# Moving the last subtraction of an FP4 rounding from VectorE to GpSimd

**Profiler page.** One profiled execution on the slowest core, in us unless ns is written; L12 is line 12 of the kernel. 1 busy time (PEld: TensorE's weight loads), 2 busy tenths in 40 slices (PEclk: granted clock), 3 DMA queues, 4 the chain that ended last, 5 costly groups with the idle time before them and its releaser, 6 DMA issues.

```text
span 3093.2 us, 41105 instructions
## 1 busy us (share of the span) xinstructions
PE 2194.1 (71%) x13697; PEld 1380.8 (45%) x13719; DVE 1782.0 (58%) x4656; ACT 1294.1 (42%) x2533; POOL 1079.6 (35%) x1152
## 2 busy tenths in 40 slices
PE   3368988888843885788888886666677776415994
PEld 2246644544432654444444443444434443313662
DVE  4873377777631444454646456787787787331434
ACT  2255544444432332556565654222344444312441
POOL 8842222322256664010000001222233322575563
PEclk9689999999956998899999998777899998557997
DMA  6229300000001112000000006990000001112335
GB/s 186 94 70 189 48 15 10 10 18 10 1 29 41 38 41 91 16 1 14 1 14 1 1 1 99 204 147 1 14 8 15 8 15 39 45 52 60 83 81 190
DMA packets 213972, 154.50 MB, mean 50 GB/s; under 512 B 31523, under 2 KB 189928, under 8 KB 213763
## 3 DMA queue, kind: packets, MB, share of 16 engines
q1 hardware_dynamic: 181696, 103.71, 16.7%
q0 software_dynamic: 15456, 35.36, 3.4%
q10 hardware_dynamic: 16614, 12.80, 1.4%
HBM read 66.14 MB, written 86.45 MB: 49 GB/s over the span
## 4 chain that ended last, share of the span: by engine, by line
PE 40%; DVE 22%; POOL 11%; ACT 9%; issue 6%; DMA 4%; SPq 1%; POOLq 0%; ACTq 0%; DVEq 0%
PE ps L2241 4%; POOL disp L2197 4%; DVE arena L1094 4%; DVE arena L1087 3%; ACT arena L357 3%; PE ps L1511 3%; PE ps L1512 3%; DVE arena L954 3%; POOL arena L1071 2%; PE ps L1980 2%; PE ps L2261 2%; PE ps L804 2%; PE ps L1489 2%; PE ps L797 2%; PE ps L1500 2%
## 5 line engine op out<-in xcount | busy, mean ns | idle before, releaser
L357 ACT ACTIVATE arena<-x_res,shift,rs 128x128 f32<-128x128 f32 x512 | 201.6, 483 | 189.7 <-DVE shift L350 140.2
L339 POOL TENSOR_SCALAR rs<-mv 128x8 f32<-128x8 f32 x32 | 7.8, 245 | 608.5 <-DVE mv L307 608.3
L1094 DVE TENSOR_REDUCE arena<-arena 128x8 f32<-128x512 f32 x256 | 162.8, 677 | 93.4 <-ACT arena L1046 73.6
L1071 POOL TENSOR_TENSOR arena<-arena 128x512 f32<-128x512 f32 x64 | 90.8, 1419 | 329.9 <-DVE arena L1097 329.9
L370 PE MATMUL ps<-cst,arena 128*128 128x128 f32 x448 | 83.0, 343 | 146.6 <-ACT arena L357 111.6
L2050 POOL TENSOR_TENSOR arena<-arena 128x256 f32<-128x256 f32 x128 | 82.2, 662 | 255.5 <-DVE arena L1097 255.5
L2204 POOL DMA_INDIRECT ydst<-arena x136 | 132.1, 972 | 108.8 <-DVE arena L2423 86.5
L961 PE MATMUL ps<-arena 128*32 128x64 f32 x4096 | 110.8, 235 | 74.2 <-POOL arena L2050 70.0
L2197 POOL DMA_INDIRECT disp<-arena x128 | 125.2, 978 | 76.1 <-issue 38.7
L980 PE MATMUL ps<-arena 128*128 128x512 f32 x256 | 143.9, 645 | 11.0 <-DVE arena L1087 11.0
L2432 DVE TENSOR_TENSOR arena<-ps,arena 128x512 f32<-128x512 f32 x68 | 47.0, 692 | 180.2 <-ACT arena L2318 180.2
(11 more groups left out here) (358 smaller groups left out, 6128.3 us busy)
## 6 DMA issues: line engine op xcount, KB each, us to landing
disp<-blank SPq DMA_DIRECT2D x6, 8450.0 KB, 90.3
arena<-disp SPq DMA_DIRECT2D x204, 65.0 KB, 1.9
arena<-ctxT SPq DMA_DIRECT2D x48, 256.0 KB
arena<-ydst SPq DMA_DIRECT2D x32, 256.0 KB, 5.2
arena<-in_upw POOLq DMA_DIRECT2D x9, 512.0 KB, 4.0
arena<-in_dnw POOLq DMA_DIRECT2D x9, 512.0 KB, 4.7
x_res<-in_x SPq DMA_DIRECT2D x16, 256.0 KB, 8.1
arena<-in_ctx SPq DMA_DIRECT2D x16, 256.0 KB, 5.6
```

What stands on the lines that cost most here:

```text
L357: last = act.activation((into or tile_of)(fl, u, t), fl.xs(i, u)[:, t * 128:(t + 1) * 128], ACT.Identity, bias=shift[:, u, t:t + 1], scale ...
L1071: eng.tensor_tensor(p3, p3, reciprocals(u, b).unsqueeze(2).to_broadcast([128, HP, S]), ALU.mult)\
L1094: dve.tensor_reduce(sums(u, b), prob[u][buf].rearrange("p (h k) -> p h k", h=HP), AX, ALU.add).then_inc(bs["sum"], 1)
```

**Timings so far.**

| | us |
|---|---|
| median of 3 executions | 3085.09 |
| lowest, highest | 3084.32, 3091.53 |
| the profiled execution, its own time | 3095.04 |
| span of the profiled execution | 3093.2 |
| stretch 1905 to 2215 us (stage 6): VectorE busy | 242.76 of 310.00 |
| the same stretch: TensorE busy | 187.62 |
| the same stretch: GpSimd busy | 82.92 |
| granted TensorE clock in that stretch | 0.78 |
| GpSimd L339 and L341, from the start of one to the end of the other | 2.06 |
| start of ScalarE L357 for pair Z, in two steps that follow each other | 2057.21, 2135.71 |
| VectorE's subtraction L1756, 128x512 and 128x1408 | 0.68, 1.61 |
| GpSimd's scaling L1775, 128x1408 | 3.24 |

**Computes.**

```python
def fp4_quant_dequant(x):
    xb = x.reshape(shape[:-1] + (shape[-1] // 16, 16))
    scale = jnp.maximum(jnp.max(jnp.abs(xb), axis=-1, keepdims=True) / 6.0, 1e-12)
    idx = jnp.searchsorted(_MID, jnp.abs(xb / scale))
    return (_GRID[idx] * jnp.sign(xb / scale) * scale).reshape(shape)

def _L2_ffn_ref(x, w_gate, w_up, w_down):
    gate = fp4_linear(x, w_gate)
    y = fp4_linear(x, w_up)
    h = jax.nn.silu(gate) * y
    return fp4_linear(h, w_down)

x = x + jnp.tanh(g_ffn[2]) * _L2_ffn_ref(_layernorm(x, axis=-1), ...)
```

**Modification.** VectorE no longer runs the subtraction that ends the rounding. GpSimd runs it in place, for each tile just before its scaling, and waits for it by a semaphore of its own. GpSimd now waits for VectorE's multiply-and-add (L1750), one instruction earlier in VectorE's chain.

```diff
-        QSTEPS = 8
+        QSTEPS = 7
...
             if besides:
                 besides(6)
-            for u in pair:
-                dve.wait_ge(q, q_past + chain(QSTEPS, i, 6, u))
-                dve.tensor_tensor(qa[u][:, 0:n], qa[u][:, 0:n], qb[u][:, 0:n], ALU.subtract).then_inc(q, 1)
...
                         pool.wait_ge(*n5("q%d" % which, chain(QSTEPS, i, QSTEPS - 1, u)))
+                        pool.tensor_tensor(qa[u][:, 0:n], qa[u][:, 0:n], qb[u][:, 0:n], ALU.subtract).then_inc(ln["plus"], 1)
+                        pool.wait_ge(ln["plus"], next_sum())
                         pool.tensor_tensor(blk(dst[u]), blk(qa[u][:, 0:n]),
                                            qsc[u][:, 0:n // QB].unsqueeze(2).to_broadcast([128, n // QB, QB]), ALU.mult)\
                             .then_inc(b5["dq%d" % which], 1)
```

**Forecast.** Stage 6 was taken as one serial chain, 78.5 us a step, where GpSimd's end counts at hidden hand-overs. Three steps of 3.1, four times 0.4, plus 1.5 and 0.6: about +12 us, 3097 us, between 3088 and 3106.

**After the run.** Change in run time: +0.81%.

| | before | after |
|---|---|---|
| median, us | 3086.26 (6 executions) | 3110.73 (6 executions) |
| lowest, highest, us | 3084.32, 3091.53 | 3107.78, 3118.14 |
| ratio, 95% interval | | 1.0081, 1.0067 to 1.0095 |
| span of the profiled execution, us | 3093.2 | 3106.0 |
| stage 6 in that execution, us | 321.07 | 342.94 |

The kernel became slower by 0.81%, about 24.5 us at the medians (the interval is 20.7 to 29.3 us). The two spans differ by 12.8 us only: in the profiled execution of the kernel before, stage 6 began at 1899.0 us, and in that of the changed one at 1888.7 us, before anything had changed. So stage 6 is compared by itself, from the first start of the deviation (L341) to the end of the last addition to x_res; there the change costs 21.87 us.

A forecast was written before the change was run, and what follows sets the result against it.

The forecast's parts named there:

- The direction: Whole kernel: slower by over 0.3%, chance 0.63; within 0.3%, 0.32; faster by over 0.3%, 0.05.
- the price of the instruction: GpSimd's subtraction, priced by its in-place addition: 1.27 us for 128x512, scaled to 3.3 us for 128x1408.
- the price of the pair: GpSimd's subtraction, own wait and scaling for two hidden tiles: 13.4 us instead of 6.45.
- The hand-over of pair Z: Second hidden pair: GpSimd ends at 2057.9 against 2054.87, 3.1 us later, all of it on the chain.
- That of x: Rounding of x: pair Z's scaling ends about 0.4 us later, four times, plus 1.5 us for the first x pair.
- The hand-over of pair A: First hidden pair: VectorE's saved 3 us lost waiting for GpSimd's deviation, and 0.5 more; 0.6 back in the last step.
- The strongest way to no loss: GpSimd's subtraction costs only L1533's 1.04 us, 2.7 at 128x1408; the rest nearly cancels, about 3086.5 us.

The follow-up runs named there:

- the second profiled execution: The full changed kernel, unaltered, profiled a second time; stage 6 took 345.61 us, 24.54 over the kernel before.

**Why the time rose by twice the forecast.**

The forecast was a loss of 12 us, 3097 us and at most 3106; measured were 3110.73 us, a loss of 24.5. The cause of the measured outcome is that the subtraction takes GpSimd twice as long as VectorE (3.16 us against 1.61 for 128x1408) at hand-overs where the next link waits for GpSimd, and that the two engines lengthen each other's instructions where the move makes them run side by side. With the subtraction on neither engine, stage 6 took 272.2 us; with it on VectorE 321.1; with it on GpSimd 342.9. VectorE's version thus costs 48.9 us of the path, and GpSimd's 70.7. In what follows, a hidden pair is two tiles of hidden values, pair A the first of a step and pair Z the second; the deviation is GpSimd's two small instructions of 128x8 (L339, L341), and the shift is the small VectorE instruction that waits for them.

**The direction, and the price of the instruction: right, the price of the pair in part by luck.** The forecast took 3.3 us for the 128x1408 subtraction on GpSimd and 13.4 us for a hidden pair with its scaling. Measured alone, the subtraction takes 3.16 us, against VectorE's 1.61, and the pair took 12.9 us (4.47, 2.59, 3.17 and 2.58 with the gaps). The sum came out near because two terms erred in opposite ways: the first subtraction was longer than forecast, the scaling shorter. The scaling's mean of 3.24 us in the kernel before was a mixture, and the chain of waits of that kernel shows both kinds: 3.91 us in the last step, beside VectorE's subtraction of the other tile, and 2.59 us for a tile with nothing large beside it. Here are the two pieces of that chain (start, us, what):

```profile
2052.28 2.59 POOL arena L1775
...
2205.15 3.91 POOL arena L1775
```

The Trainium skill, "GPSIMD Engine Reference", section 3.1, gives 1.96 times VectorE's time for a two-input addition of 2048 values; the trace agrees, with 3.16 over 1.61, or 1.96.

**The hand-over of pair Z: right. That of x: right in its sum only.** The forecast had GpSimd's end at pair Z 2.6 us later, counted from VectorE's multiply-and-add of that pair, 10.4 us in four steps. Measured: 2.1 us in each of three steps and 3.05 us in the last, 9.3 us in all. The 2.1 us are GpSimd's 12.9 us instead of 6.45, less the 4.4 us by which it starts earlier. For the rounding of x the forecast had 0.4 us a step and 1.5 us more in the first, 3.1 us in all. Measured were 3.2 us, but 3.1 of them in the first step and 0.1 in the other three together; the second profiled execution had 4.9 us.

**The hand-over of pair A: wrong, and this is the whole of the miss in stage 6.** The forecast let VectorE arrive 3 us early at the shift, wait there for GpSimd's deviation, and lose 0.5 us a step; in the last step, which has no shift, it gave the 3 us back. That is 1.5 us of loss in three steps and a gain of 3.1 in the fourth, together -1.6 us. Measured: +2.7 us in each of three steps and +1.2 in the last, together +9.3. These 10.9 us are the whole distance between the forecast of 12 us and the 21.9 us of stage 6; the other terms erred by 1 us together, the other way. The failed step put what the two engines do to each other's instructions at nothing, although the kernel before shows it: besides the scaling's 3.91 us, its last step has VectorE's scale instruction of 0.32 us a pair at 2.19 us, beside GpSimd's scaling. Two things failed in the step:

- VectorE did not arrive early. The scale instruction of 128x88 took 3.08 us for the pair instead of 0.32, because it met GpSimd's second subtraction, and the multiplication by the reciprocals took 4.41 instead of 3.09. That is 4.1 us lost for 3.07 saved. In the last step, without any shift, the pairs of lengths are 5.03 against 2.19 and 4.52 against 3.09: 4.3 us lost, and 1.2 us more in all. These are the rows of that step, first the kernel before, then the changed one:

```profile
2189.56 2.19 DVE L1730 TENSOR_SCALAR arena<-arena 128x88 f32<-128x88 f32 x2
...
2192.86 3.09 DVE L1736 TENSOR_TENSOR arena<-arena 128x1408 f32<-128x1408 f32 x2
```

```profile
2193.78 5.03 DVE L1730 TENSOR_SCALAR arena<-arena 128x88 f32<-128x88 f32 x2
...
2199.91 4.52 DVE L1736 TENSOR_TENSOR arena<-arena 128x1408 f32<-128x1408 f32 x2
```

  Delaying GpSimd until VectorE was done with both tiles shortened GpSimd's first subtraction from 4.47 to 3.16 us, the same thing seen from the other side.
- The deviation did not take 2.06 us but 4.58, and its two small instructions ran beside VectorE's multiplication (1.62 and 2.81 us instead of 0.24 and 1.67). VectorE then waited 1.63 us for it; with the shift put two instructions later, 1.7 us went from each of three steps.

In the three steps with the shift it is the end of the deviation that releases VectorE, so there the miss of 2.2 us a step is the deviation's 2.5 us more, less 0.5 us for the shorter pair, and 0.2 us between the instructions. VectorE's own 4.1 us are hidden behind that wait, and 1.0 us of loss was left when the wait was gone. In the last step, without a shift, they are the whole miss: 1.2 us lost instead of 3.1 gained.

The Trainium skill, "SBUF — State Buffer", section "Who interferes with whom", says that a VectorE instruction with two SBUF inputs contends with a GpSimd instruction that reads SBUF, that one in a two-port mode contends with GpSimd too, and that whoever issues first gets the shared ports while "the other fully blocks". The trace agrees beside GpSimd's large instructions: 0.32 to 3.08 us for the scale instruction, 3.09 to 4.41 for the multiplication, and 3.17 to 4.47 for GpSimd's subtraction, while the reduction (3.11 us) and the gating from PSUM (0.95 us) kept their lengths. The scale instruction has one SBUF input; that it runs in a two-port mode no run tests.

The test of the failed step is the run with the hidden subtraction of pair A alone back on VectorE. The stretch between the two hidden pairs returned to 79.09 us for the four steps, from 88.4, and the kernel took 9.2 us less than the full change on the same chip (3107.56 against 3116.71 us). At pair A the path does not go on from the scaled values: in the changed kernel it runs through GpSimd's whole stretch only to the deviation behind it, and from there to VectorE's shift. So the loss came from the engines' meeting and from the deviation queued behind the pair.

**The strongest way to no loss, a GpSimd subtraction at 1.04 us for 128x512:** it did not happen. The 1.04 us were read from an instruction that multiplies one tile by itself; the subtraction of two tiles took 1.27 us alone and 1.65 beside VectorE.

What stays open: leaving the subtraction out gained 48.9 us where VectorE's instructions are only 35.5 us long. Of the 13.4 us more, 4.7 lie behind pair Z, where GpSimd also starts ahead of VectorE's addition to x_res, and 8.1 in the stretches with the x rounding and the gate and up matmuls. TensorE's granted clock in the stage was then 0.83 and not 0.78 (with the change 0.75), so it may have had a part in this, but how much was not isolated. The same holds for the clock's part in the loss.

**What to carry to other kernels.**

Before moving an instruction from VectorE to GpSimd, look at what waits at the hand-over: if the next link waits there, the engine's load is no argument, and the longer instruction counts in full. Then lay GpSimd's longer stretch over VectorE's timeline and mark each VectorE instruction that would fall beside it and that lost time beside GpSimd in a trace, here those with two SBUF inputs and the scale instruction with one input and two constants; the time that VectorE saves can be lost in these meetings, as 3.07 us were here against 4.1. Do the same for GpSimd's small instructions that stand behind the moved one, here 4.58 us instead of 2.06. And a mean in a group of GpSimd rows may mix met and unmet instructions, so price by the shortest rows and add the meetings by hand.

**What was not expected of the hardware.**

- Instructions of VectorE and GpSimd lengthened each other by most of the other's length: VectorE's instruction pair of 0.32 us by 2.8 us beside a GpSimd subtraction of 3.17, and GpSimd's subtraction of 3.16 us by 1.3 us beside a VectorE instruction of 1.6.
- GpSimd's small 128x8 power instruction (L341) did not hold VectorE's masking (L1741): in the kernel with the shift put two instructions later, the latter kept its 1.69 us beside it, though the power instruction's own record is 2.94 us long. In the kernel before, VectorE's multiplication of 3.09 us starts 0.54 us before the power instruction below has ended, and keeps its length. Length of a record and time for which it holds the other engine are not the same. The Trainium skill, "SBUF — State Buffer", section "Who interferes with whom", says that whoever issues first gets the shared ports for the whole instruction; these runs show less for the small one, and the measurement decides.

```profile
2034.92 1.67 POOL L341 TENSOR_TENSOR rs<-rs,power 128x8 f32<-128x8 f32 x1
...
2036.05 3.09 DVE L1736 TENSOR_TENSOR arena<-arena 128x1408 f32<-128x1408 f32 x2
```

- Behind GpSimd's longer hand-over of x of pair Z, TensorE's granted clock came back later. In the third step TensorE stood 2.80 and 0.36 us around the first transposes of that pair in the kernel before, and 1.79 and 1.70 us in the changed one. The two windows below are the gate and up matmuls that follow, in the changed kernel (stretch, its length, busy us and counts of TensorE, its weight loads, VectorE, ScalarE and GpSimd, then the granted clock and DMA): 4.6 us at 0.50, the lower level of 1.2 GHz, before it rose to 0.98. In the kernel before the lower level was left about 2.4 us after the first of these matmuls. That the split of the pause made the difference is not shown. Over stage 6 the granted clock was 0.78 before and 0.75 after.

```profile
2088.40:2093.00 4.60, 4.60 (x9) 2.69 (x9) 0.52 (x1) 1.52 (x3) 0.00 (x0) 0.50 0.00 0
2093.00:2095.60 2.60, 2.60 (x9) 1.35 (x7) 2.22 (x6) 0.93 (x2) 0.00 (x0) 0.98 0.00 0
```
